# Ternary weights on ScalarE, reordered loads in the front, and another sequence of turns

### Which function is being tuned?

```python
# w_eff: codebook-quantized weight plus a LoRA term
w_eff = w_q + lora_delta
y = x @ w_eff.T
# attention with ternary weights
scale = 1.0 / clip(mean(abs(w)), 1e-5)          # Wq, Wk, Wv, Wo, one scale each
q = clip(round(w * scale), -1.0, 1.0) / scale
x = x + attention(layernorm(y), q_of(Wq, Wk, Wv, Wo))
# routed LoRA layer, then the feed-forward
z = x @ W.T + 2 * top2_lora(x)
ws = max(abs(W), axis=1) / 127                  # one scale per row of Wg, Wu, Wd
Wq = clip(round(W / ws), -127, 127)
x = x + down(quant(silu(gate(quant(rms(z)))) * up(quant(rms(z)))))
```

### What was edited?

ScalarE rounds and clips the ternary weights (Copy with a bias, then Sign) where GpSimd did it (min and add, then max and add). ScalarE's table scaling moves behind the chunks and its w_eff means behind chunk 5. The down blocks 0 and 1 are loaded ahead of chunks 4 and 5, blocks 2 and 3 around chunk 6. GpSimd waits for VectorE's diagonal matrix before it makes its own. VectorE's codebook steps move behind its four additions. The loop has other TURNS, and the fourth slot enters a round at stage 25 instead of 27. The diff:

```diff
--- before.py
+++ after.py
@@ -68,6 +68,7 @@
         expert_no, ones = const(E), const(P)
         ident_bf = sb("ident_bf", [P, P], bf16)
         neg_half = sb("neg_half", [P, 1])
+        less_magic = sb("less_magic", [P, 1])
         eps = sb("eps", [P, 2])
         mask_h = sb("mask_h", [P, HALF])
         v_m = sb("v_m", [P, SLOTS, 2, KV])
@@ -210,10 +211,10 @@
 
 
 
-        TURNS = ("2013323231010203221021023102301210103210032032010320130213123021"
-                 "3101213303120130330130210223031200123021232130132011321023121231"
-                 "20132303")
-        ENTER = (33, 31, 23, 27)
+        TURNS = ("2031332332101032302202231301210023213103101002102303020230130211"
+                 "2321113012031032013321320313202013120013203102030123113211202123"
+                 "12301230")
+        ENTER = (33, 31, 23, 25)
         ORDER, nxt = [], list(ENTER)
         for turn_of in map(int, TURNS):
             ORDER.append((turn_of, STAGES[nxt[turn_of] % len(STAGES)], nxt[turn_of] // len(STAGES)))
@@ -300,15 +301,21 @@
             with nc.allow_non_contiguous_dma(reason="router columns, once"):
                 sp.dma_start(w_c2[:, :, D + ER:W2N], d["c2_wr"]).then_inc(ld["c2"], 16)
             sp.dma_start(b_c2[:, :], d["c2_b"]).then_inc(ld["c2"], 16)
-            for c in range(BUFS, FC):
+
+            def load_down(q):
+                sp.dma_start(d_f[q], d["ffn_wd"][q]).then_inc(ld_d[q], 16)
+
+            sp.wait_ge(w_eff_mid, 1)
+            load_down(0)
+            load_down(1)
+            load_rows(BUFS)
+            load_rows(BUFS + 1)
+            sp.wait_ge(cast_ready, 4)
+            load_down(2)
+            load_rows(BUFS + 2)
+            load_down(3)
+            for c in range(BUFS + 3, FC):
                 load_rows(c)
-                q = c - (FC - KC)
-                if q >= 0:
-                    if q < 2:
-                        sp.wait_ge(w_eff_mid, 1)
-                    else:
-                        sp.wait_ge(cast_ready, 4)
-                    sp.dma_start(d_f[q], d["ffn_wd"][q]).then_inc(ld_d[q], 16)
 
             def stage(s, k, it):
                 t = it * SLOTS + s
@@ -338,6 +345,7 @@
             pool.dma_start(ids[:, :], d["ids"]).then_inc(ld["vec"], 16)
             nc.gpsimd.memset(v_m[:, :, :, :], 0.0).then_inc(v_zero, 1)
             nc.gpsimd.memset(neg_half[:, :], -0.5)
+            nc.gpsimd.memset(less_magic[:, :], -MAGIC)
             nc.gpsimd.memset(eps[:, 0:1], 1e-5)
             nc.gpsimd.memset(eps[:, 1:2], 127.0 * 127.0 * 1e-6)
             nc.gpsimd.memset(euler[:, :], E_HI).then_inc(c_ready, 1)
@@ -350,16 +358,9 @@
 
             pool.wait_ge(ld["consts"], 32)
             pool.wait_ge(prep, 2)
+            pool.wait_ge(diag_ok, 1)
             nc.gpsimd.tensor_tensor(diag2.rearrange("p (j n) -> p j n", n=P), rows(ident, KC * KC),
                                     cols(sl[:, 0:KC * KC], P), ALU.mult).then_inc(diag2_ok, 1)
-
-            pool.wait_ge(ste_ok, 1)
-            for j, (src, _) in enumerate(ternary):
-                pool.wait_ge(tern_scale, j + 1)
-                nc.gpsimd.tensor_scalar(src, src, 1.0, MAGIC, ALU.min, ALU.add).then_inc(tern_round, 1)
-            for j, (src, dst) in enumerate(ternary):
-                pool.wait_ge(tern_round, j + 1)
-                nc.gpsimd.tensor_scalar(dst, src, MAGIC - 1.0, -MAGIC, ALU.max, ALU.add).then_inc(cast_ready, 1)
 
             for c, n in enumerate(gu_rows):
                 pool.wait_ge(f_scale, c + 1)
@@ -440,22 +441,29 @@
 
 
             act.wait_ge(w_stats, 1)
+            act.wait_ge(c_ready, 1)
             for j, (src, _) in enumerate(ternary):
                 A(src, src, ACT.Copy, scale=wrecip[:, j:j + 1]).then_inc(tern_scale, 1)
-            for tab in (cos_t, sin_t):
-                A(tab[:, 0:D], tab[:, 0:D], ACT.Copy, scale=wmean[:, 0:1])
-                last = A(tab[:, D:QK], tab[:, D:QK], ACT.Copy, scale=wmean[:, 1:2])
-            last.then_inc(tabs_ok, 1)
-            act.wait_ge(w_eff_mid, 1)
-            for c in range(KC):
-                A(norm[:, c * D:(c + 1) * D], w_eff[:, c, :], ACT.Copy, scale=-1.0 / D, accum_out=w_mean[:, c:c + 1]).then_inc(w_mean_ok, 1)
-
+            for j, (src, _) in enumerate(ternary):
+                act.wait_ge(tern_scale, j + 1)
+                A(src, src, ACT.Copy, bias=MAGIC).then_inc(tern_round, 1)
+            for j, (src, dst) in enumerate(ternary):
+                act.wait_ge(tern_round, j + 1)
+                A(dst, src, ACT.Sign, bias=less_magic[:, 0:1]).then_inc(cast_ready, 1)
             for c, n in enumerate(gu_rows):
                 act.wait_ge(f_T, c + 1)
                 for j, w in enumerate((w_gate, w_up)):
                     src = psum[2 * (c % BUFS) + j][:, 0:256].bitcast(i16).rearrange("p (k n) -> p k n", k=KC)[:, :, 0:n]
                     last = A(w[:, :, c * P:c * P + n], src, ACT.Copy, bias=-OFF)
                 last.then_inc(f_ev, 1)
+                if c == 5:
+                    act.wait_ge(w_eff_mid, 1)
+                    for i in range(KC):
+                        A(norm[:, i * D:(i + 1) * D], w_eff[:, i, :], ACT.Copy, scale=-1.0 / D, accum_out=w_mean[:, i:i + 1]).then_inc(w_mean_ok, 1)
+            for tab in (cos_t, sin_t):
+                A(tab[:, 0:D], tab[:, 0:D], ACT.Copy, scale=wmean[:, 0:1])
+                last = A(tab[:, D:QK], tab[:, D:QK], ACT.Copy, scale=wmean[:, 1:2])
+            last.then_inc(tabs_ok, 1)
 
             def out_rows(r):
                 dst, lo, hi = row_parts[r]
@@ -585,12 +593,6 @@
             diag3 = diag.rearrange("p (j n) -> p j n", n=P)
             V.tensor_tensor(diag3, rows(ident, KC * KC), cols(sl[:, KC * KC:2 * KC * KC], P), ALU.mult).then_inc(diag_ok, 1)
 
-            dve.wait_ge(ld["cb"], 16)
-            step(V.tensor_reduce(cbx[:, 0:1], cbk[:, :], AX.X, ALU.max, apply_absolute_value=True))
-            step(V.tensor_scalar(cbx[:, 1:2], cbx[:, 0:1], 1e-8, None, ALU.max))
-            step(V.reciprocal(cbx[:, 2:3], cbx[:, 1:2]))
-            step(V.tensor_scalar(cbk[:, :], cbk[:, :], cbx[:, 2:3], None, ALU.mult))
-
             dve.wait_ge(delta_mm, 1)
             dve.wait_ge(ld["w"], 16)
             for c in range(KC):
@@ -598,6 +600,12 @@
                 part = wg[:, c * D:(c + 1) * D]
                 last = V.scalar_tensor_tensor(part, psum[c][:, :], 0.5, part, ALU.mult, ALU.add)
             step(last)
+            dve.wait_ge(ld["cb"], 16)
+            step(V.tensor_reduce(cbx[:, 0:1], cbk[:, :], AX.X, ALU.max, apply_absolute_value=True))
+            step(V.tensor_scalar(cbx[:, 1:2], cbx[:, 0:1], 1e-8, None, ALU.max))
+            step(V.reciprocal(cbx[:, 2:3], cbx[:, 1:2]))
+            step(V.tensor_scalar(cbk[:, :], cbk[:, :], cbx[:, 2:3], None, ALU.mult))
+
             dve.wait_ge(bc_mm, 1)
             for c in range(KC):
                 last = V.tensor_tensor(norm[:, c * D:(c + 1) * D], wg[:, c * D:(c + 1) * D], psum[4 + c][:, :], ALU.mult)
```

### Where does the old version spend its time?

One profiled execution on the slowest core, in us unless ns is written; L12 is line 12 of the kernel. 1 busy time (PEld: TensorE's weight loads), 2 busy tenths in 40 slices (PEclk: granted clock), 3 DMA queues, 4 the chain that ended last, 5 costly groups with the idle time before them and its releaser, 6 DMA issues.

```text
span 955.2 us, 19508 instructions
## 1 busy us (share of the span) xinstructions
PE 813.2 (85%) x7717; PEld 442.4 (46%) x7789; DVE 725.5 (76%) x1657; ACT 502.5 (53%) x1001; POOL 541.6 (57%) x535
## 2 busy tenths in 40 slices
PE   5203678999899989999899989998999999998995
PEld 2102335554455445544555455544554455445552
DVE  4963649876888678877887698868877788779774
ACT  3304435565456555654656555655555555555563
POOL 4396534477436753676437744575367535764375
PEclk9655779999999999999999999999999999999999
DMA  8206300002100220012001200012002200120001
GB/s 322 67 0 243 113 1 2 1 1 99 35 2 1 68 68 1 2 58 76 2 2 34 80 23 1 1 67 68 2 1 68 68 1 2 34 100 2 1 7 39
DMA packets 20539, 42.07 MB, mean 44 GB/s; under 512 B 2736, under 2 KB 3408, under 8 KB 20064
## 3 DMA queue, kind: packets, MB, share of 16 engines
q1 hardware_dynamic: 20112, 39.94, 12.1%
q0 software_dynamic: 336, 0.88, 0.4%
HBM read 32.42 MB, written 8.39 MB: 43 GB/s over the span
## 4 chain that ended last, share of the span: by engine, by line
PE 57%; DVE 17%; ACT 9%; POOL 9%; DMA 4%; issue 3%; SPq 0%; POOLq 0%; DVEq 0%
PE bank L972 10%; PE bank L904 10%; PE bank L989 9%; PE bank L892 5%; PE bank L949 4%; PE bank L1005 4%; PE bank L978 3%; PE bank L969 3%; PE bank L961 2%; ACT area L548 2%; PE bank L930 2%; DMA xT<-in_x_T 2%; POOL area L359 2%; DVE area L803 2%; DVE area L799 1%
## 5 line engine op out<-in xcount | busy, mean ns | idle before, releaser
L409 POOL TENSOR_TENSOR area<-area,up_s 128x512 f32<-128x512 f32 (+1 forms) x96 | 111.6, 1167 | 118.1 <-DVE area L799 117.8
L413 POOL TENSOR_TENSOR area<-area 128x512 f32<-128x512 f32 (+1 forms) x96 | 111.3, 1163 | 21.0 <-DVE area L803 17.5
L904 PE MATMUL bank<-w_eff,xT 128*128 128x512 f32 x256 | 115.8, 598 | 2.6 <-DMA xT<-in_x_T 1.4
L972 PE MATMUL bank<-w_c,area 128*128 128x512 f32 x256 | 115.1, 592 | 0.0
L548 ACT ACTIVATE area<-area,small 128x512 f32<-128x512 f32 (+1 forms) x96 | 65.1, 678 | 73.7 <-DVE area L799 73.7
L989 PE MATMUL bank<-w_up,work_bf 128*128 128x512 bf16 (+1 forms) x376 | 89.8, 357 | 4.3 <-DVE area L803 3.5
L989 PE MATMUL bank<-w_gate,work_bf 128*128 128x512 bf16 (+1 forms) x360 | 85.0, 356 | 6.4 <-ACT work_bf L544 5.5
L803 DVE SCALAR_TENSOR_TENSOR area<-area,bank 128x512 f32<-128x512 f32 (+1 forms) x96 | 60.5, 630 | 32.9 <-ACT area L548 32.9
L1005 PE MATMUL bank<-w_down,area 128*128 128x512 bf16 (+1 forms) x344 | 80.8, 383 | 5.2 <-ACT area L557 4.7
L799 DVE TENSOR_TENSOR area<-bank,gate_s 128x512 f32<-128x512 f32 (+1 forms) x96 | 60.2, 628 | 31.3 <-PE bank L989 31.2
L390 POOL TENSOR_TENSOR area<-area 128x640 f32<-128x640 f32 x32 | 49.3, 1542 | 54.6 <-DVE area L721 54.6
(11 more groups left out here) (187 smaller groups left out, 1894.3 us busy)
## 6 DMA issues: line engine op xcount, KB each, us to landing
xT<-in_x_T SPq DMA_DIRECT2D x32, 256.0 KB, 2.8
xw<-in_x_tok SPq DMA_DIRECT2D x32, 256.0 KB, 2.9
out<-xw SPq DMA_DIRECT2D x32, 256.0 KB, 2.0
area<-in_ffn_wd SPq DMA_DIRECT2D x4, 688.0 KB, 6.4
xw<-in_ffn_wg SPq DMA_DIRECT2D x10, 256.0 KB, 4.0
xw<-in_ffn_wu SPq DMA_DIRECT2D x10, 256.0 KB, 4.9
area<-in_w_qkv SPq DMA_DIRECT2D x1, 1536.0 KB, 14.2
area<-in_w_cond SPq DMA_DIRECT2D x1, 1024.0 KB, 10.7
```

The lines of the kernel that those rows point to most:

```text
L409: nc.gpsimd.tensor_tensor(hid_u[s][:, lo:hi], hid_g[s][:, lo:hi], up_s[:, lo:hi], ALU.mult).then_inc(hid_ok.sem[s], 1)
L413: nc.gpsimd.tensor_tensor(hid_u[s][:, lo:hi], hid_u[s][:, lo:hi], hid_t[s][:, lo:hi], ALU.mult).then_inc(hid_ok.sem[s], 1)
L904: last = MM(B[1][:, :], xT[s][:, c, :], w_eff[:, c, :], start=c == 0, stop=c == KC - 1)
L972: MM(B[0][:, :], x1T[s][:, c, :], w_c2[:, c, 0:D], start=c == 0, stop=False)
```

### What were the times without the change?

| what | before |
|---|---|
| median of 3 runs | 957.46 us (955.62 to 958.99) |
| profiled execution: time / span | 957.01 / 955.2 us |
| TensorE busy | 813.2 us, 85% |
| VectorE busy | 725.5 us, 76% |
| GpSimd busy | 541.6 us, 57% |
| ScalarE busy | 502.5 us, 53% |
| DMA, mean over the span | 44 GB/s |

### What happened to the run time?

New time over old: 0.9618, so faster.

The changed kernel took 921.01 us (919.32 to 922.27, 4 runs) against 957.69 us before, 36.7 us less; the ratio is 0.9618 (95% interval 0.9594 to 0.9641). The profiled execution took 921.4 us, with a span of 919.6 us.

A forecast was written before the change was run, and what follows sets the result against it. Ahead of the loop one chain was taken to bound the kernel, GpSimd its longest piece. The loop starting near 87 instead of 116.6 us saves 28 to 30, turns zero: 957.5 less 30 is 927 us, 8 in 10 between 915 and 940.

The forecast's parts named there:

- GpSimd can round the first rows near 44 to 46 us instead of 75.34: Ahead of the loop: with its ternary work gone, GpSimd starts rounding feed-forward rows earlier, a gain of about 30 us.
- ScalarE's two further passes: Ahead of the loop: ScalarE rounds and clips the ternary weights in about 10 us, from about 37 to 48 us.
- Loads that start at 44 end near 69: Ahead of the loop: rows 4 to 10 and four down blocks, about 6.2 MB at 247 GB/s, take 25 us.
- Freeing VectorE of simultaneous GpSimd passes: Ahead of the loop: VectorE without GpSimd passes beside it may give 1 to 3 us more.
- The tail: End of the front: first down scales to the loop's first matmul, 98.44 to 116.58 us, stays at 18 us.
- The new sequence of turns: In the loop: nothing in the profile favours either order, so put at zero, give or take 9 us.
- The feared case: In the loop: TensorE waits 4 per cent longer, some 32 us, ending near 960 us; chance of slower 0.03.

### Why was the prediction right, and where its steps missed?

The forecast was 927 us, and the kernel took 921.0 us against 957.7 before. The main cause of the 36.7 us is that GpSimd's two passes over the ternary weights, rounding and clipping, left the chain of work that ended last ahead of the loop. They held GpSimd for 36 us (38.99 to 75.24 us) while every feed-forward row waited for its rounding, and their place was taken by 10 us of ScalarE work that nothing on the chain waits for. Moving these passes alone, with the old loads and the old turns, took the kernel from 958.4 to 929.0 us. Putting them alone back into the changed kernel gave 949.1 us, where the changed kernel had taken 921.0 us.

- "GpSimd can round the first rows near 44 to 46 us instead of 75.34." Right in mechanism, but 2.5 to 4.5 us too late: the first rows were rounded from 41.49 us.
- ScalarE's two further passes were put at about 10 us, from 37 to 48 us. They took 9.9 us, from 33.57 to 43.31 us.
- "Loads that start at 44 end near 69." The start was mis-sized: the first loads were issued at 39.88 us, and the last row scales were done at 64.5 us. The length came out (24.6 us against 25), but not by the forecast's working, which divided 6.2 MB by 247 GB/s, and that is partly luck. 247 GB/s was a mean over 72 to 96 us of the kernel before, where the first 5.9 us had no load; in 84 to 96 us the same queue moved 372 GB/s, and after the change 319 GB/s in 48 to 60 us. Towards the end (60 to 72 us) VectorE, busy 11.65 of 12 us, and not the loads set the pace.
- "Freeing VectorE of simultaneous GpSimd passes may give 1 to 3 us more." Too small. The diagonal matrix fell from 5.59 to 2.30 us, since GpSimd now waits for it, and the last w_eff pass from 4.21 to 2.29 us, since GpSimd's ternary passes are gone: 5.2 us together. With the ternary passes put back and the rest of the change kept, the w_eff pass took 4.21 us again, and the loop began 3.2 us earlier than before (113.42 against 116.58 us); the whole 3.2 us were there when GpSimd took up the ternary weights (35.83 against 38.99 us). The 5.2 us are about the distance between the loop's start (82.1 us) and the forecast of it (87 us).
- The tail, from the first scales of the down blocks to the loop's first matmul, was to stay at 18 us. It was 17.7 us.
- The new sequence of turns, the order in which the four slots issue their stages, was put at zero. It is small but not zero. From the first to the last condition matmul (the one with w_eff, which begins each tile) the new sequence takes 739.9 to 740.9 us in four traces, the old one 743.2 to 744.1 us in four; to the end of the span it is 836.0 against 838.7 us on average. In the new front it measured 3.0 us (919.9 against 922.9 us), with intervals that overlap. In the old front it measured 6.7 us (958.4 to 951.7 us), ratio 0.9929 (0.9903 to 0.9956). Whether the old front really gets more out of it, and why, stays open: the intervals of the two gains overlap, and the one execution of that kernel with a trace was its slowest, with a span 1.1 us shorter than before.
- The feared case, a sequence that makes TensorE wait 32 us longer, did not come.

So 927 us was 6 us too high. The loop's start was forecast 5 us late (87 against 82.1 us) and the turns were credited with nothing. The new order of loads shows no gain that stands out of the scatter. The ternary passes alone, with the old loads, bring the loop's start to within 4.5 us of the full change, and 3.7 of these 4.5 us are there before the first row scale; from that scale to the loop it is 43.0 us with the old loads and 42.3 to 43.6 us in four traces with the new. Neither the loads nor ScalarE's new order was undone by itself.

The SBUF — State Buffer page of the Trainium skill, section "SBUF: two separate sides", describes the pair of ports that VectorE and GpSimd share as an exclusive lock, taken by GpSimd's operations and by those of VectorE that run in a two-port mode or read two inputs from SBUF (the latter only against a GpSimd operation that reads SBUF): whoever starts first holds it for the whole instruction, and the other fully blocks. The trace of the kernel before agrees with it in part: a 128x2 VectorE operation that takes 0.17 to 0.35 us after the change took 7.00 us and ended at 56.95 us, with GpSimd's pass at 56.92 us. It does not agree for the last w_eff pass, a sum of two inputs in SBUF beside a GpSimd pass from SBUF to SBUF: this began at 41.45 us inside GpSimd's first pass (38.99 to 46.07 us) and ended at 45.66 us, ahead of it, slowed from 2.29 to 4.21 us and not blocked to the pass's end. There the measurement decides.

### What carries over to other kernels?

Read an engine's place in the chain, not its share of busy time: GpSimd was busy 57% of the span, but 36 us of it stood in series ahead of all row work, and ScalarE did the same passes in 10 us beside other work. When an operation leaves GpSimd, look for two gains: its own length on the chain (36 us here), and the VectorE operations on the chain next to it that fall back to their undisturbed time (1.9 us here, for the w_eff pass). A load rate taken as the mean of a window with idle parts understates what the queue does once it is fed: here 247 GB/s over 24 us, of which the second half ran at 372 GB/s.

### What did the runs show of the hardware?

- GpSimd's speed differed widely between operations of one input. Rounding a 128x512 block by multiply and add took 691 ns, while min and add, or max and add, on 128x512 took 1,910 to 1,920 ns and 7.08 us on 128x2048. What makes the difference (the arithmetic, the slices of w_qkv, or constants in place of a scale per partition) wasn't separated; w_o is one whole block of 2048 columns and took 7.08 us as well. The GPSIMD Engine Reference of the Trainium skill, section "Engine selection", calls one-input elementwise work roughly line-rate; the 7.08 us don't bear that out, against 1.29 us for a VectorE operation with two scalars on 128x2048 in the same front, and the measurement decides.
- ScalarE's Copy with a constant bias took 1,895 ns and its Sign with a bias per partition 1,988 ns on 128x2048. The Trainium skill, page ScalarE: Activation LUTs, section "What ACT_TABLE_LOAD costs", gives 186 ns plus 0.833 ns per column (1,892 ns, an estimate from the page) for the first and about 1,990 ns for the second: the trace agrees.
- A VectorE operation of two elements per partition took 7.00 us beside a GpSimd pass of 7.08 us, in the trace before and again in the one with the ternary passes put back; another of the same shape took 0.17 us beside a GpSimd pass of 1.9 us. VectorE's 128x2048 product for the diagonal matrix took 5.59 us beside a GpSimd operation and 2.30 us without, and its 128x2048 sum for w_eff 4.21 and 2.29 us.
- When the constants land varies: at 9.1 us in the trace before and at 11.5 us in one with the new front, where the diagonal matrix began 2.7 us and the loop 3.4 us later than in the first trace of the full change.
